# The start of a scan: one store moved into the sync engine's loop, decays copied first, four casts moved to GpSimd

## What was changed

The store of group 6's parts goes out of its place ahead of the loop and into the loop of the first pass, after its second load. Group 7's part store goes from the second eighth of block 3 to that of block 4. GpSimd copies the decays of the first two chunks (Ast) ahead of their Uw. The casts that make the last group's xmi go from ScalarE to GpSimd, two of them ahead of the chunks of block 4 and two ahead of those of block 5, each pair with its two subtractions for xlo.

```diff
                 store_b(l * G + G - 2, G - 2)
-                store_parts(l * G + G - 2, G - 2)
                 for ps in range(PASSES):
...
+                            if ps == 0 and (c2, s8) == (0, 1):
+                                store_parts(l * G + G - 2, G - 2)
...
-                            if ps == 0 and (c2, s8) == (3, 1):
+                            if ps == 0 and (c2, s8) == (4, 1):
                                 store_parts(l * G + G - 1, G - 1)
...
+                def stage_decay(ps, cn, s0, h):
+                    pl.wait_ge(ac_r, cn * (QW * CH) - 2 * QW * CH + QW * CH + READY)
+                    alone(pl)
+                    pl.tensor_copy(Ast[:, h, :, :], pass_tables[ps][2][:, :, ds(s0, CH)]).then_inc(pl_a, 1)
+
-                def stage(ps, c2, h):
+                def stage(ps, c2, h, first=False):
...
+                    if first:
+                        stage_decay(ps, cn, s0, h)
                     pl.wait_ge(pe_w, cn * (QW * CH) - 2 * QW * CH + QW * CH + W0)
...
-                    pl.wait_ge(ac_r, cn * (QW * CH) - 2 * QW * CH + QW * CH + READY)
-                    alone(pl)
-                    pl.tensor_copy(Ast[:, h, :, :], At[:, :, ds(s0, CH)]).then_inc(pl_a, 1)
+                    if not first:
+                        stage_decay(ps, cn, s0, h)
...
-                    stage(0, 0, h)
+                    stage(0, 0, h, True)
...
-                last_parts(l * G + G - 1)
-                with pl.Fori(4, 6) as c2:
+                it = l * G + G - 1
+                pl.wait_ge(xq_st, it * 48 + 48)
+                pl.wait_ge(eC_r, it + 1)
+                alone(pl)
+                for c2 in range(2):
+                    for k in (2 * c2, 2 * c2 + 1):
+                        pl.wait_ge(xr1_r, it * TT + k + 1 + TT)
+                        alone(pl)
+                        pl.tensor_copy(xmi[:, k, :], xr1[:, k, :]).then_inc(xmi_r, 1)
+                    for k in (2 * c2, 2 * c2 + 1):
+                        pl.wait_ge(xmi_r, it * TT + k + 1)
+                        pl.tensor_tensor(xlo[:, k, :], xr1[:, k, :], xmi[:, k, :], ALU.subtract).then_inc(xlo_r, 1)
                     for h in range(2):
-                        stage(0, c2, h)
+                        stage(0, 4 + c2, h)
...
-                    if n == 18:
-                        middle_part(it, 0)
...
-                    if n == 21:
-                        middle_part(it, 1)
...
-                        middle_part(it, 2)
...
-                    if n == 23:
-                        middle_part(it, 3)
```

## What the kernel has to compute

```python
def step(h, inputs):
    ad, bd, xt, ct = inputs
    h = jnp.clip(h * ad[:, :, None] + bd[:, :, None] * xt[:, None, :], -10.0, 10.0)
    yt = jnp.einsum('bd,bdh->bh', ct, h)
    return (h, yt)
_, ys = jax.lax.scan(step, h0, (Ad.transpose(1, 0, 2), Bd.transpose(1, 0, 2),
                                xn.transpose(1, 0, 2), Cm.transpose(1, 0, 2)))
y = ys.transpose(1, 0, 2) + D * xn
return y * jax.nn.silu(gate) @ W_out.T
```

## The kernel as it stood

| what | value |
|---|---|
| time, median of 3 runs | 1873.09 us (1866.85 to 1877.58) |
| time of the profiled execution | 1871.75 us, span 1869.9 us |
| PE (TensorE) busy | 1706.0 us, 91% of the span |
| DVE (VectorE) busy | 1631.1 us, 87% |
| ACT (ScalarE) busy | 1311.0 us, 70% |
| POOL (GpSimd) busy | 678.6 us, 36% |
| R on ScalarE, L1003 | 632.9 us in 1016 instructions |
| q on VectorE, L1980 | 610.6 us in 1008 instructions |

### Its profile

The page is one execution under the profiler, slowest core; times in us unless marked ns, Lnnn a source line. Parts: engine busy times, 40 slices in busy tenths (PEclk is TensorE's granted clock), DMA queues, the critical chain, the costliest instruction groups (busy, mean ns, idle before and its releaser), DMA issues.

```text
span 1869.9 us, 46093 instructions
## 1 busy us (share of the span) xinstructions
PE 1706.0 (91%) x14896; PEld 770.1 (41%) x14896; DVE 1631.1 (87%) x2490; ACT 1311.0 (70%) x2218; POOL 678.6 (36%) x693
## 2 busy tenths in 40 slices
PE   6899999999988999889999998889997899999989
PEld 3555555555553555322222223444553222222244
DVE  3799999999975999979999997669999899999966
ACT  3565646555544888889999991058988899999910
POOL 0232323232321222466666650002224566665400
PEclk9999999999998999889999999999998999999989
DMA  4000000000000435445445648613344554456587
GB/s 155 2 1 1 1 2 30 2 1 0 2 1 34 160 139 177 163 163 169 144 154 188 217 145 256 191 65 137 147 164 161 177 167 149 145 189 215 157 252 262
DMA packets 127192, 228.32 MB, mean 122 GB/s; under 512 B 36084, under 2 KB 61940, under 8 KB 118004
## 3 DMA queue, kind: packets, MB, share of 16 engines
q1 hardware_dynamic: 127064, 226.67, 36.7%
HBM read 143.27 MB, written 83.36 MB: 121 GB/s over the span
## 4 chain that ended last, share of the span: by engine, by line
PE 51%; DVE 25%; ACT 9%; issue 8%; DMA 4%; DVEq 1%; POOL 1%; SPq 1%; ACTq 0%; POOLq 0%
PE PS L1437 9%; PE PS L1420 9%; PE PS L1019 8%; PE PS L1247 5%; ACT R L1003 5%; DVE q L1980 5%; DVE sm L1578 3%; PE PS L1085 3%; PE PS L1491 3%; DMA sgp<-sg_d 3%; PE PS L1282 2%; PE PS L1440 2%; PE PS L1257 2%; PE PS L1299 2%; ACT ex L733 2%
## 5 line engine op out<-in xcount | busy, mean ns | idle before, releaser
L1003 ACT ACTIVATE R<-q,Ast 128x512 f32<-128x512 f32 x1016 | 632.9, 708 | 43.7 <-DVE q L1980 37.6
L1980 DVE SCALAR_TENSOR_TENSOR q<-R,PS 128x512 f32<-128x512 f32 x1008 | 610.6, 679 | 21.4 <-PE PS L1420 18.2
L597 POOL TENSOR_TENSOR Uw<-Ub,rowmask 96x512 bf16<-96x512 bf16 x256 | 335.1, 1342 | 171.2 <-PE PS L1420 154.3
L1420 PE MATMUL PS<-xq,Uw 97*128 97x512 bf16 x1024 | 328.2, 395 | 50.8 <-DVE q L1980 36.0
L1437 PE MATMUL PS<-q,Wy 128*32 128x512 f32 x2016 | 283.4, 617 | 0.6 <-DVE q L1980 0.4
L1247 PE MATMUL PS<-X,Win 128*128 (+1 forms) x512 | 243.2, 618 | 4.3 <-DVEq L1761 2.9
L1420 PEld LDWEIGHTS PS<-xq,Uw 97*128 97x128 bf16 x1024 | 85.4, 97 | 367.4 <-DVE q L1980 318.8
L1019 PE MATMUL PS<-xn,Wl 128*128 128x512 f32 x384 | 190.1, 619 | 0.0
L1247 PEld LDWEIGHTS PS<-X,Win 128*128 128x128 f32 x512 | 94.6, 195 | 108.0 <-issue 108.0
L525 POOL TENSOR_TENSOR ex<-ex,rs 128x1024 f32<-128x1024 f32 x32 | 76.8, 2400 | 169.0 <-DVE rs L1581 169.0
L1782 DVE SCALAR_TENSOR_TENSOR acc<-xp,Wc,acc 128x512 f32<-128x512 f32 x192 | 134.6, 750 | 2.5
(11 more groups left out here) (167 smaller groups left out, 2697.7 us busy)
## 6 DMA issues: line engine op xcount, KB each, us to landing
xq<-xpart_d SPq DMA_DIRECT2D x384, 192.0 KB
sg_d<-sg SPq DMA_DIRECT2D x16, 1024.0 KB, 5.4
xn_d<-z SPq DMA_DIRECT2D x16, 1024.0 KB, 4.0
y_d<-ys SPq DMA_DIRECT2D x64, 256.0 KB, 3.8
xnp<-xn_d SPq DMA_DIRECT2D x16, 1024.0 KB, 7.2
sgp<-sg_d SPq DMA_DIRECT2D x16, 1024.0 KB, 10.0
yt<-y_d SPq DMA_DIRECT2D x32, 512.0 KB, 7.0
xpart_d<-xh SPq DMA_DIRECT2D x16, 512.0 KB, 2.9
```

The source lines that it names most:

```text
L597: pl.tensor_tensor(Uw[0:XROWS, h, w, :, :, :], Ub[0:XROWS, w, 0:N, ds(s0, CH)].rearrange("p n t -> p t n").unsqueeze(2).broadcast_to([XROW ...
L1003: act.activation((end if end and (h, t) == (1, CH - 1) else R)[:, w, :], q[:, t % 2, w, :], ACT.Relu, scale=Ast[:, h, w, t:t + 1], bias=CL ...
L1420: pe.matmul(PS[:, w, :], Uw[0:KROWS, h, w, t, :, :].rearrange("p b n -> p (b n)"), xq[0:KROWS, hb, w, s8 % XT, :], start=True, stop=True). ...
L1980: v.scalar_tensor_tensor(out=q[:, s8 % 2, w, :], in0=R[:, w, :], scalar=2 * CLIP, in1=PS[:, w, :], op0=ALU.min, op1=ALU.subtract).then_inc ...
```

## On the chip

Run time stayed within half a per cent, down by 0.47%.

The changed kernel takes 1861.57 us (median of 22 runs, 1854.83 to 1870.62), the kernel before, run beside it, 1870.99 us: a ratio of 0.9953, 95% interval 0.9938 to 0.9967. That is 8.8 us of 1870.99, with an interval of 6.2 to 11.6.

What follows compares the result with a forecast made beforehand. ScalarE, tightest at each scan's head, caps the gain at 4.3 plus 3.1, together 7.4 us, plus about 1 us from smaller waits, all reaching the end; later VectorE is full. Forecast 1864.5 us, between 1858 and 1870.

Steps and rivals of the forecast that it cites:

- The wait for xq goes, and the loads go out some 10 us sooner: Head of each layer's scan: TensorE's 3.85 us wait before step 8 vanishes; the loop's first two loads issue some 10 us sooner.
- The gain is capped by ScalarE's own work: Scan steps 8 and 9: ScalarE is busy up to its waits, limiting the gain to 4.3 and 3.1 us, 7.4 together.
- the smaller waits: The two steps after ScalarE's main waits at the scan's head: about 1 us more gained.
- All of it reaches the end: Later in the scan VectorE works back to back, so the whole gain of 7.4 plus about 1 us reaches the end.
- The decays copied first bring nearly nothing: GpSimd's staging of the first chunks: copying decays earlier gains nearly nothing, since the same chunk also waits for its last Uw.
- The moved casts bring nothing, as VectorE sets the step there: Where the casts ran: no gain from moving them, as VectorE was busy 19.93 of 20 us, ScalarE 19.39.
- GpSimd has room for casts of about 1 us: Same 20 us stretch: GpSimd, busy 8.81 us, can take casts of about 1 us, estimated from a 1.13 us xlo subtraction.
- The way to a slower kernel: GpSimd's casts take several times 1 us, next chunks are staged late: some 1880 us; chance of over 0.5% slower 0.04.

## Afterwards

### Why the prediction was right, and where its terms were off

The main cause is the place of one DMA in the sync engine's queue. Before the change, group 6's part store stood ahead of the loads of the scan loop and waited for xlo, which GpSimd finished only after it had staged two chunks. In the first layer the two loads behind it went out 22.0 and 25.3 us after step 0, though the steps whose buffers they refill were over long before: with the store behind them they go at 9.0 and 17.5 us. TensorE then waited for xq before step 8, 3.85 us in the first layer and 3.46 in the second, and ScalarE, which follows VectorE in the chain, waited 1.11 and 3.21 us at steps 8 and 9 of the first layer. With the store moved alone the kernel took 1860.41 us against 1869.95 (ratio 0.9947, 0.9928 to 0.9966); with everything but that move it took 1872.37 us (1.0005, 0.9992 to 1.0018). So the store carries the whole of the 8.8 us that the change brings (1861.57 against 1870.99 us, ratio 0.9953).

- **The wait for xq goes, and the loads go out some 10 us sooner.** Right: the only wait for xq that is left, of 0.27 us, stands ahead of the second layer's first step. In the first layer the first load goes 13.0 us sooner (22.04 to 9.00 us after step 0), the second 7.8.
- **The gain is capped by ScalarE's own work, 4.3 us in layer 1 and 3.1 in layer 2, and about 1 us from the steps behind.** The cap was the right one: eight R stand in a row at steps 8 and 9, in 5.00 us, without idle time. The size was too low: q of step 14 starts earlier after step 0 by 5.25 us in the first layer and 4.67 in the second (52.60 - 47.35 and 51.37 - 46.70), 9.9 us together and not 8.4. The term that was too small is that of the smaller waits, 1 us where 2.5 came. ScalarE's waits at steps 10 and 11 of the kernel before, the last on each line, are 1.6 us by themselves and are gone after; the other 0.9 us is not traced to a wait.

```profile
818.52 2.56 ACT L1003 ACTIVATE R<-q,Ast 128x512 f32<-128x512 f32 x4 [0.34 <-DVE q L1980]
...
821.71 2.56 ACT L1003 ACTIVATE R<-q,Ast 128x512 f32<-128x512 f32 x4 [0.47 <-DVE q L1980]
...
1468.37 2.56 ACT L1003 ACTIVATE R<-q,Ast 128x512 f32<-128x512 f32 x4 [0.35 <-DVE q L1980]
...
1471.55 2.56 ACT L1003 ACTIVATE R<-q,Ast 128x512 f32<-128x512 f32 x4 [0.46 <-DVE q L1980]
```

  The 4.3 us of the first layer also holds something of that one execution. After its wait for xq TensorE ran slowly (granted clock 0.68 from 808 to 818 us), and in the first layer of the kernel before the slow stretch still covered the 32 matmuls ahead of step 9, in the second layer it did not:

```profile
808.00:818.00 10.00, 9.78 (x100) 4.38 (x100) 5.17 (x9) 5.67 (x11) 3.36 (x5) 0.68 0.57 186
```

```profile
812.17 1.94 PE L1282 MATMUL PS<-z,Wx 128*32 128x128 f32 x32
...
1463.08 1.05 PE L1282 MATMUL PS<-z,Wx 128*32 128x128 f32 x32
```

  ScalarE's wait at step 9 was 3.21 us in the first layer and 2.04 in the second, and 1.84 and 1.83 us with everything but the store's move.
- **All of it reaches the end.** This step missed in the profiled execution. In layer 1, 2.1 us of the 5.25 are lost again between steps 14 and 17: those steps take 12.75 us in place of 10.67. There TensorE runs at a granted clock of 0.57, most of the time at the lower of its two levels (1.2 and 2.4 GHz), as a window of the kernel after shows, and the matmuls that the split of B on VectorE waits for come late, in its timeline (the last line is that of the second layer):

```profile
822.00:834.00 12.00, 11.29 (x43) 3.64 (x43) 9.95 (x20) 7.96 (x13) 5.42 (x5) 0.57 0.28 87
```

```profile
824.19 1.94 PE L1447 MATMUL PS<-q,Wy 128*32 128x512 f32 x8
...
828.98 1.94 PE L1447 MATMUL PS<-q,Wy 128*32 128x512 f32 x8
...
831.28 0.80 PE L1314 MATMUL PS<-rB,ident 128*128 128x128 f32 x2
...
832.65 0.29 DVE L1873 CAST tvp<-PS 128x128 bf16<-128x128 f32 x1 [1.87 <-issue]
...
1475.76 0.49 PE L1314 MATMUL PS<-rB,ident 128*128 128x128 f32 x2
```

  The eight matmuls of y take 1.07 us at the full clock. In layer 2 the clock is as low (0.57 from 1464 to 1472 us), but at full again when B's matmuls come, and nothing is lost (10.88 us). With the store moved alone 1.1 us is lost in layer 2, where a slow stretch covers B's matmuls, and 0.2 us in layer 1. In the trace the too small term and this loss nearly cancel, so it is luck in part that the total came out so close: 8.6 us forecast, 8.8 measured.
- **The decays copied first bring nearly nothing.** Right, together with the casts: with both in and the store left in place there is no difference (1.0005). ScalarE no longer waits for Ast at step 4 of the first layer (1.74 us before), but for q, whose matmuls wait 0.70, 0.90 and 0.90 us for the Uw of the same chunk.
- **The moved casts bring nothing, as VectorE sets the step there.** Right: from step 17 to step 23 the first layer takes 17.95 us with the casts on ScalarE (81.22 - 63.27) and 17.95 us without (78.05 - 60.10), though ScalarE is 1.4 us less busy.
- **GpSimd has room for casts of about 1 us.** Right as to room: TensorE waited for no Uw behind the casts (855 to 900 us, first layer). A cast took about half of the estimate, 0.58 us (1.16 us for two). The way to a slower kernel, casts several times longer, did not occur.

What stays open: why the slow stretch of TensorE begins and ends at other steps in one layer or execution than in another.

### What to carry to other kernels

Here a DMA that waited for a late producer held up all that stood behind it in its queue. Look there for transfers whose own conditions are long met, and let those go first. Moving the store behind two loads gave 9.9 us by its ratio, where making its producer earlier gave 4.3, because the producer then ran beside VectorE and lengthened its instructions by 2.2 us in each layer. And work taken off an engine that was 97% busy in a stretch was worth nothing there, as its neighbour was at 99.7%: six steps took 17.95 us with it and without it.

### What the runs showed of the hardware

GpSimd at work lengthened VectorE's short instructions several times over, but not all of them. Beside GpSimd's subtraction of two SBUF tiles, an instruction that reads one tile from PSUM and one from SBUF kept its 0.28 us, while the two that read only SBUF tiles took 1.63 and 1.12 us in place of 0.29 (with xlo made between the first two chunks). The kernel before has it too, unnoticed: the last part of B, from two SBUF tiles, takes 1.31 us while GpSimd stages Uw, and 0.29 us at 842.29, when GpSimd runs nothing:

```profile
778.04 1.31 DVE L1869 TENSOR_TENSOR tvp<-tvr,tvp 128x128 bf16<-128x128 f32 x1
...
842.29 0.29 DVE L1869 TENSOR_TENSOR tvp<-tvr,tvp 128x128 bf16<-128x128 f32 x1
```

The Trainium skill, on its page "SBUF — State Buffer", section "Who interferes with whom", states that a VectorE instruction with two SBUF inputs contends with a GpSimd instruction that reads SBUF, and that one with a single SBUF input outside the two-port modes does not. The trace agrees on both: 1.63 and 1.12 us for the first kind, 0.28 us for the one that reads PSUM and a single SBUF tile. A cast from one SBUF tile to another was lengthened as well: in the kernel before, that of the middle part of B takes 0.66 us beside the staging of Uw and 0.23 us at 842.03.

In the first layer of both kernels TensorE's matmuls slow down at the same place of the scan, after TensorE has stood idle for 1.4 us and then run single matmuls with gaps of 0.21 us. The length of the slow stretch differs: eight matmuls that take 1.07 us at the full clock took 1.85 us at one step of the kernel before, and 1.94 us at two steps of the kernel after. In the second layer of the kernel after they slowed a step earlier, to 1.92 and 1.94 us, after an idle time of 0.52 us and single matmuls with gaps of 0.21 to 0.24 us.
